# Normalising rows on GpSimd instead of ScalarE in one stage of a decoder layer

## Chip, core and metric

The kernel runs on one core of a Trainium2 chip. The metric is the device time of one launch in microseconds; below, a run is one launch. The engines of the core are called TensorE (PE in profile rows), VectorE (DVE), ScalarE (ACT), GpSimd (POOL) and SyncE (SP, which here only issues DMAs). Each runs its own instructions in order and waits on semaphores for the others.

## What is computed

The reference is a decoder layer on 2048 tokens of width 512: self-attention with fake-quantised q, k and v, then a second attention block whose projections take fp8 inputs, then a gated feed-forward block; after each a layer normalisation. The part that matters here is the input of the second block:

```python
def _div_clamp_fp8(x, scale):
    y = jnp.clip(x.astype(jnp.float32) / scale, -FP8_MAX, FP8_MAX)
    y = y.astype(jnp.bfloat16).astype(jnp.float32)
    return _fp8_roundtrip(y)

def _ln(x, w, b):
    mu = jnp.mean(x, axis=-1, keepdims=True)
    var = jnp.mean(jnp.square(x - mu), axis=-1, keepdims=True)
    return (x - mu) * jax.lax.rsqrt(var + EPS) * w + b

ln_out = _ln(hidden_states, ln_w, ln_b)
# for q, k, v (x) and qx (the cross query), each with a scale of its own:
xq = _div_clamp_fp8(ln_out, in_scale)
```

## The kernel before

The kernel runs five stages one after the other, with a barrier of all engines between them. `stage1` makes `x1`, 2048 rows of 512. `quantise_inputs` (line 965) is the first part of the second block: it normalises the rows of `x1`, transposes them, scales them with four pairs of column vectors, and rounds three of the four results to the fp8 grid. `attend` (line 1181) follows and reads them back from HBM.

`quantise_inputs` takes the rows in four groups (`NTG`) of 512 (`TG`), each a tile of 128 partitions by `J` = 4 rows by 512, in two buffers `x`. A group goes through these steps, in which n is the group:

- SP loads the rows (`load_rows`, L1006). Groups 0 and 1 are loaded at the start. Group n + 2 is loaded behind the first store of group n.
- VectorE takes mean and variance of each row (`moments`, L1129 and L1133).
- GpSimd makes `rstd` and `shift` = -mean * rstd of them (`inverse_deviation`, L1044 to L1050, four instructions on 128x4), with `half` as the exponent of a power.
- ScalarE writes x * rstd + shift over the rows in place (`normalise`, L1077, four activations of 128x512) and signals `normed`.
- TensorE transposes the rows into PSUM (L1068): 16 transposes, in pairs of buffers.
- Six items per group, that is 24 in all, each half of the columns for one of three results: ScalarE scales twice (`scale`, L1083, 2 x 128x512), VectorE clips (`clip`, L1138, 128x1024 bf16), ScalarE takes a scaled magnitude (`magnitude`, L1098), VectorE rounds with it in two steps of two inputs each (`from_power`, L1144; `back_to_grid`, L1152). The item's `yb` and `c` have three buffers, so ScalarE can be some items ahead of VectorE.
- The fourth result (`scale_cross`, L1083) is scaled by ScalarE between items and rounded in the next stage.
- SP stores each result when its two items are done.

Beside this the stage prepares the first weights of the next one (`W`, a `PairWeights`), in four steps s: VectorE sums and means (`sum_rows`, `mean_rows`, L920 and L928), GpSimd subtracts the mean (`centre`, L935), ScalarE and VectorE split the result (`split_high` L944, `split_low` L953). VectorE's `mean_rows` of step s + 1 waits for `centre` of step s, and all four stand ahead of VectorE's first clip.

The order on each engine is written out by hand. On ScalarE `normalise(0)` comes first. `normalise(n + 1)` comes in front of `scale` of the third item of group n. On VectorE `moments(n + 1)` comes in front of the clip of the second item of group n, and the three steps of an item are run one and two items apart. On GpSimd `inverse_deviation(0)`, the four `centre` and the other `inverse_deviation` follow each other. In GpSimd's order nothing else stands in this stage after its identity matrix.

Of the kernel before, what the change touches and what calls it, by code (L numbers as in the profile page):

```python
# [26 lines left out]
ALU = mybir.AluOpType  # L27
ACT = mybir.ActivationFunctionType
# [18 lines left out]
def wait(eng, sem, value):  # L47

    if isinstance(value, int) and value <= 0:
        return  # L50
    eng.wait_ge(sem, value)
# [27 lines left out]
def identity(nc, pool, ap, sem, n0):  # L79

    nc.gpsimd.memset(ap, 0.0).then_inc(sem, 1)
    pool.wait_ge(sem, n0 + 1)
    nc.gpsimd.affine_select(out=ap, in_=ap, compare_op=ALU.not_equal, fill=1.0, base=0,
                            pattern=[[-1, P]], channel_multiplier=1).then_inc(sem, 1)
# [766 lines left out]
NTG = TOK // TG  # L851
# [113 lines left out]
def quantise_inputs(nc, x_d, cols_d, xs_d, y3_d, W):  # L965


    EPS, J = 1e-5, TG // P
    K, BUF, H = 4, 3, KB // 2
    HB = TG // SEQ  # L970
    with ExitStack() as ctx:
        m = Mem(nc, ctx, "qi")
        x = [m.sb(f"x{i}", [P, J, D]) for i in range(2)]
# [4 lines left out]
        ve, rstd, half = m.sb("ve", [P, J]), m.sb("rstd", [P, J]), m.sb("half", [P, J])  # L978
        nmu, shift = m.sb("nmu", [P, J]), m.sb("shift", [P, J])
# [8 lines left out]
        stats_ready, mv_ready, ve_ready, nmu_ready, rstd_ready, shift_ready = (  # L988
            m.sem(n) for n in ("stats_ready", "mv_ready", "ve_ready", "nmu_ready", "rstd_ready", "shift_ready"))
        normed, xT_done = m.sem("normed"), m.sem("xT_done")  # L990
# [10 lines left out]
        @block.sync  # L1001
        def _(sp):
            def load_rows(n):
                if n >= 2:
                    sp.wait_ge(xT_done, KB * (n - 1))
                sp.dma_start(x[n % 2][:, :, :], x_v[n]).then_inc(loaded[n % 2], 16)  # L1006

            def store(n, i):
                sp.wait_ge(quantised, n * PER + (i + 1) * H)
                for b in range(HB):  # L1010
                    sp.dma_start(xs_d[0, HB * n + b, :, i, :, :], xo[:, i, :, b * SEQ:(b + 1) * SEQ]).then_inc(xo_out[i], 16)

            def store_cross(n):
                sp.wait_ge(y3_ready, n + 1)
                for b in range(HB):
                    sp.dma_start(y3_d[HB * n + b], y3[:, n % 2, :, b * SEQ:(b + 1) * SEQ]).then_inc(y3_out[n % 2], 16)

            load_rows(0)
            sp.dma_start(cols[:, :, :], cols_d).then_inc(consts, 16)
            W.load_scales(sp)  # L1020
            for s in range(KB):
                W.load(sp, s)
            load_rows(1)
            for n in range(NTG):
                for i in range(K - 1):
                    store(n, i)
                    if i == 0 and n + 2 < NTG:
                        load_rows(n + 2)
                store_cross(n)
            for i in range(K - 1):  # L1030
                sp.wait_ge(xo_out[i], 16 * HB * NTG)
            for i in range(2):
                sp.wait_ge(y3_out[i], 16 * HB * NTG // 2)

        @block.gpsimd
        def _(pool):
            identity(nc, pool, ident[:, :], ident_ready, 0)
            nc.gpsimd.memset(half[:, :], -0.5).then_inc(ident_ready, 1)
            pool.wait_ge(ident_ready, 3)

            def inverse_deviation(n):
                pool.wait_ge(mv_ready, n + 1)
                wait(pool, normed, n)
                nc.gpsimd.tensor_scalar(ve[:, :], mv[:, :, 1], EPS, None, ALU.add).then_inc(ve_ready, 1)  # L1044
                nc.gpsimd.tensor_scalar(nmu[:, :], mv[:, :, 0], -1.0, None, ALU.mult).then_inc(nmu_ready, 1)
                pool.wait_ge(ve_ready, n + 1)
                nc.gpsimd.tensor_tensor(rstd[:, :], ve[:, :], half[:, :], ALU.pow).then_inc(rstd_ready, 1)
                pool.wait_ge(nmu_ready, n + 1)
                pool.wait_ge(rstd_ready, n + 1)
                nc.gpsimd.tensor_tensor(shift[:, :], nmu[:, :], rstd[:, :], ALU.mult).then_inc(shift_ready, 1)  # L1050

            inverse_deviation(0)
            for s in range(KB):
                W.centre(pool, s)
            for n in range(1, NTG):
                inverse_deviation(n)

        @block.tensor
        def _(pe):
# [11 lines left out]

        @block.scalar
        def _(act):
            def normalise(n):
                act.wait_ge(shift_ready, n + 1)
                for j in range(J):
                    last = nc.scalar.activation(x[n % 2][:, j, :], x[n % 2][:, j, :], ACT.Identity, bias=shift[:, j:j + 1],  # L1077
                                                scale=rstd[:, j:j + 1])
                last.then_inc(normed, 1)

            def affine(dst, n, i, k):
                act.wait_ge(xT_done, n * KB + k + 1)
                return nc.scalar.activation(dst, xT_ps[KB * (n % 2) + k][:, :], ACT.Identity, bias=a_b[:, i, k:k + 1],  # L1083
                                            scale=a_w[:, i, k:k + 1])

            def scale(q):
                n, i, h = ITEMS[q]
                if q >= BUF:
                    act.wait_ge(t_ready, q - BUF + 1)
                for a in range(2):  # L1090
                    last = affine(yb[:, q % BUF, a, :], n, i, 2 * h + a)
                last.then_inc(y_ready, 1)

            def magnitude(q):
                act.wait_ge(yb_ready, q + 1)
                if q >= BUF:
                    act.wait_ge(quantised, q - BUF + 1)
                nc.scalar.activation(c[:, q % BUF, :, :], yb[:, q % BUF, :, :], ACT.Abs, scale=2.0 ** 20).then_inc(c_ready, 1)  # L1098

            def scale_cross(n, k):  # L1100
                if n >= 2:
                    act.wait_ge(y3_out[n % 2], 16 * HB * (n // 2))
                last = affine(y3[:, n % 2, k, :], n, K - 1, k)
                if k == KB - 1:
                    last.then_inc(y3_ready, 1)

            normalise(0)
            act.wait_ge(cols_ready, 2)
            total = len(ITEMS)
            for q in range(total + AHEAD):  # L1110
                if q < total:
                    n, i, h = ITEMS[q]
                    if i == 1 and h == 0 and n + 1 < NTG:
                        normalise(n + 1)
                    scale(q)
                if q >= AHEAD:
                    magnitude(q - AHEAD)
                if q < total:
                    if i >= 1:
                        scale_cross(n, 2 * (i - 1) + h)  # L1120
                    if n == 0 and q < KB:
                        W.split_high(act, q)
# [683 lines left out]
def stage2(nc, A, x1, cat_d):  # L1806
    xs_d = nc.dram_tensor("xs", (2, NB, P, 3, KB, SEQ), F32, kind="Internal").ap()
    y3_d = nc.dram_tensor("y3", (NB, P, KB, SEQ), BF16, kind="Internal").ap()
    with ExitStack() as ctx:
        W = PairWeights(nc, Mem(nc, ctx, "pw"), A)  # L1810
        quantise_inputs(nc, x1, A["ln_cols"], xs_d, y3_d, W)
        attend(nc, A, xs_d, y3_d, cat_d, W)
# [1089 lines left out]
```

## Time and profile before

| | us |
|---|---|
| runs before | 2797.83, 2800.26, 2804.76 (median 2800.26) |
| the profiled execution | 2808.52 |
| its span, first to last instruction | 2806.7 |
| the quantising stage in it, first `bn_stats` to last `back_to_grid` | 378.27 to 488.06, 109.8 |
| the stage before, last step of VectorE | 368.64 |
| the next stage, first matmul | 498.44 |

All rows are of the one profiled execution; times in them are microseconds from the start of its span, durations with "mean ns" are in nanoseconds. A row of instructions has its start, its duration, engine, line, operation, output and inputs, their shapes, and in square brackets the idle time of that engine in front of it with what ended it. Durations of neighbouring instructions of one engine overlap by some 0.08 us, as each begins while the last one drains.

### The profile page before, as it was taken

What the parts mean: (1) busy time and instruction counts of PE and PEld (TensorE: products, weight loads), DVE (VectorE), ACT (ScalarE), POOL (GpSimd) and SP (SyncE); (2) the same over time, 40 slices, a digit from 0 to 9 for tenths busy, and PEclk for the clock granted to TensorE, in tenths of its full rate; (3) what the DMA queues carried; (4) which work ended last, traced back from release to release, by engine and by line L of the source; (5) the groups of instructions that cost most, each with busy time, mean ns of one, the idle gap of its engine ahead of it and who ended that gap; (6) DMA issues with size and microseconds to landing.
All of it is one profiled execution on the core that took longest, in us unless ns stands there. A gap on an engine that the chain in (4) does not pass through costs nothing. (4 is left out here: it accounts for less than half of the span.)

```text
span 2806.7 us, 45173 instructions
## 1 busy us (share of the span) xinstructions
PE 2482.8 (88%) x15672; PEld 2101.9 (75%) x15672; DVE 1873.3 (67%) x3012; ACT 1563.4 (56%) x3866; POOL 1110.1 (40%) x1224
## 2 busy tenths in 40 slices
PE   5788721799999999999999969995999799999998
PEld 4555510698989888888888858874999688888886
DVE  4788867588898888776766669773999732121222
ACT  3799957477777776676766644232777612121211
POOL 3344320467676666565555500342333311111111
PEclk6899965899999999999999979997999899999999
DMA  4211135645454544343333134434321141212112
GB/s 150 103 46 46 39 121 184 213 155 169 157 169 149 173 151 141 108 128 113 104 106 99 36 102 158 109 102 136 97 81 47 24 152 60 105 61 105 60 60 90
DMA packets 209793, 309.46 MB, mean 110 GB/s; under 512 B 46401, under 2 KB 137153, under 8 KB 201025
## 3 DMA queue, kind: packets, MB, share of 16 engines
q1 hardware_dynamic: 209568, 306.58, 33.1%
q8 instruction: 127, 2.08, 0.3%
q14 instruction: 98, 0.79, 0.1%
HBM read 236.09 MB, written 70.45 MB: 109 GB/s over the span
## 5 line engine op out<-in xcount | busy, mean ns | idle before, releaser
L2661 POOL TENSOR_TENSOR s_a_r<-s_a_f,s_a_r 128x512 fp32r<-128x512 f32 x64 | 82.6, 1291 | 458.9 <-ACT s_a_r L2740 458.9
L1373 PE MATMUL at_pq_ps<-pw_w_hi,at_xq 128*128 128x512 f32 x512 | 215.2, 420 | 50.3 <-DMA at_xq<-xs 40.1
L1542 ACT ACTIVATE at_e<-at_s_ps,at_nmax 128x256 f32<-128x256 f32 x512 | 237.2, 489 | 5.2 <-DVE at_nmax L1731 5.2
L2823 DVE TENSOR_TENSOR s_a_f<-s_g_s,s_u_ps 128x512 f32<-128x512 f32 x64 | 44.0, 687 | 286.2 <-PE s_u_ps L2692 264.3
L1617 POOL TENSOR_TENSOR at_q_rs<-at_q_var,at_half 128x4 f32<-128x4 f32 x128 | 128.8, 1006 | 252.6 <-DVE at_q_var L1687 252.6
L1552 ACT CAST at_pT_hi<-at_pT_ps 128x1024 fp32r<-128x1024 f32 x128 | 130.4, 1019 | 176.3 <-PE at_pT_ps L1456 176.3
L1731 DVE TENSOR_REDUCE at_nmax<-at_s_ps 128x4 f32<-128x1024 f32 x128 | 156.6, 1224 | 82.9 <-PE at_s_ps L1439 77.4
L1373 PE MATMUL at_pq_ps<-pw_w_lo,at_xq 128*128 128x512 f32 x512 | 205.2, 401 | 0.0
L1624 POOL TENSOR_TENSOR at_k_rs<-at_k_var,at_half 128x2 f32<-128x2 f32 x128 | 145.9, 1140 | 149.3 <-DVE at_k_var L1694 149.2
L2681 PE MATMUL s_g_ps<-ff_xT,s_w 128*128 128x512 f32 x768 | 192.0, 399 | 9.5 <-DVE s_w L2751 9.5
L2692 PE MATMUL s_u_ps<-ff_xT,s_w 128*128 128x512 f32 x768 | 189.1, 395 | 0.0
L2736 ACT ACTIVATE s_g_s<-s_g_ps 128x512 f32<-128x512 f32 x64 | 38.5, 601 | 253.7 <-PE s_g_ps L2687 253.7
L2681 PEld LDWEIGHTS s_g_ps<-ff_xT,s_w 128*128 128x128 f32 x768 | 145.8, 190 | 44.9 <-DVE s_b_w L2808 9.7
L2706 PE MATMUL s_d_ps<-s_w,s_a_r 128*128 128x512 f32 x768 | 177.0, 389 | 0.0
L1754 DVE TENSOR_TENSOR at_pT_lo<-at_pT_ps,at_pT_hi 128x1024 fp32r<-128x1024 f32 x128 | 156.0, 1219 | 27.5 <-ACT at_pT_hi L1552 27.5
L1396 PE MATMUL at_pkv_ps<-pw_w_hi,at_xkv 128*128 128x512 f32 x512 | 171.7, 396 | 1.2 <-DVE at_kn L1713 1.2
L2692 PEld LDWEIGHTS s_u_ps<-ff_xT,s_w 128*128 128x128 f32 x768 | 144.4, 188 | 34.4
L1646 POOL TENSOR_TENSOR at_q_lo<-at_q_f,at_q_hi 128x512 fp32r<-128x512 f32 x128 | 167.2, 1306 | 0.2
L2706 PEld LDWEIGHTS s_d_ps<-s_w,s_a_r 128*128 128x128 f32 x768 | 144.2, 188 | 30.5
L1746 DVE TENSOR_TENSOR at_pn<-at_e,at_rden 128x1024 f32<-128x1024 f32 x128 | 156.3, 1221 | 2.3
L1373 PEld LDWEIGHTS at_pq_ps<-pw_w_hi,at_xq 128*128 128x128 f32 x512 | 98.0, 191 | 70.5 <-issue 52.7
L1439 PE MATMUL at_s_ps<-at_k_hi,at_q_hi 128*128 128x256 f32 x512 | 150.4, 294 | 0.0
(295 smaller groups left out, 7780.1 us busy)
## 6 DMA issues: line engine op xcount, KB each, us to landing
at_xkv<-xs SPq DMA_DIRECT2D x64, 1024.0 KB, 5.0
at_xq<-xs SPq DMA_DIRECT2D x64, 512.0 KB, 3.9
ff_xT<-xnT SPq DMA_DIRECT2D x32, 1024.0 KB, 6.7
cat<-at_cat SPq DMA_DIRECT2D x128, 128.0 KB, 1.8
s_yb<-cat SPq DMA_DIRECT2D x64, 256.0 KB, 2.7
xs<-qi_xo SPq DMA_DIRECT2D x24, 512.0 KB, 3.7
s_raw<-in_wproj SPq DMA_DIRECT2D x32, 256.0 KB, 3.0
xnT<-s_xT SPq DMA_DIRECT2D x16, 512.0 KB, 4.0
```

The source lines that it names most:

```text
L1373: last = nc.tensor.matmul(pq_ps[j][:, :], xq[d % NX][:, k, tok], w[:, par, k, 0:QC], start=(k == 0 and y == 0), stop=(k == KB - 1 and y == 1))
L1396: last = nc.tensor.matmul(pkv_ps[:, :], xkv[d % NKV][:, i - 1, k, tok], w[:, par, k, QC:WC], start=(k == 0 and y == 0), stop=(k == KB - 1 ...
L1439: last = nc.tensor.matmul(s_ps[:, i, :], q[u][:, i * P:(i + 1) * P], k[:, keys], start=(a == 0), stop=(a == 2))
L1542: last = nc.scalar.activation(e[u][:, i, :], s_ps[:, i, :], ACT.Exp, bias=nmax[u][:, i:i + 1], accum_out=den[u][:, i:i + 1])
L1624: nc.gpsimd.tensor_tensor(k_rs[:, j, :], k_var[:, j, :], half[:, 0:2], ALU.pow).then_inc(k_scaled, 1)
L1646: nc.gpsimd.tensor_tensor(q_lo[u][:, :], q_f[u][:, :], f32(q_hi[u][:, :]), ALU.subtract).then_inc(q_ready[u], 1)
L1731: nc.vector.tensor_reduce(nmax[u][:, :], s_ps[:, :, :], axis=AX.X, op=ALU.max, negate=True).then_inc(max_ready, 1)
L1746: nc.vector.tensor_tensor(pn[u][:, :, :], e[u][:, :, :], rden[u][:, :].unsqueeze(2).to_broadcast([P, 4, KEYS]), ALU.mult).then_inc(p_ready, 1)
L1754: nc.vector.tensor_tensor(pT_lo[:, :, :, :].rearrange("p a i c -> p (a i c)"), pT_ps[:, :, :, :].rearrange("p a i c -> p (a i c)"), f32(pT ...
L2681: nc.tensor.matmul(g_ps[u % 2][:, :], w[0][y][:, k, cols], xT[z][:, k, :], start=(k == 0 and i == 0), stop=False)
L2692: last = nc.tensor.matmul(u_ps[u % 2][:, :], w[1][y][:, k, cols], xT[z][:, k, :], start=(k == 0 and i == 0), stop=(k == KB - 1 and i == 2))
L2706: last = nc.tensor.matmul(d_ps[j][:, :], a_r[y][:, f, j * P:(j + 1) * P], w[2][z][:, f, :], start=(f == 0 and i == 0), stop=(f == FB - 1 a ...
```

## The change

GpSimd's order gets `normalise(n)` behind each `inverse_deviation(n)`: four `tensor_scalar` on 128x512 float32, in place, x * rstd + shift with both taken per row from SBUF. ScalarE's function of that name goes with its two calls. `normed` is signalled once per group as before, from GpSimd. All waits of other engines stay.

```diff
@@ GpSimd @@
+            def normalise(n):
+                pool.wait_ge(shift_ready, n + 1)
+                for j in range(J):
+                    last = nc.gpsimd.tensor_scalar(x[n % 2][:, j, :], x[n % 2][:, j, :], rstd[:, j:j + 1], shift[:, j:j + 1],
+                                                   ALU.mult, ALU.add)
+                last.then_inc(normed, 1)
+
             inverse_deviation(0)
+            normalise(0)
             for s in range(KB):
                 W.centre(pool, s)
             for n in range(1, NTG):
                 inverse_deviation(n)
+                normalise(n)
@@ ScalarE @@
-            def normalise(n):
-                act.wait_ge(shift_ready, n + 1)
-                for j in range(J):
-                    last = nc.scalar.activation(x[n % 2][:, j, :], x[n % 2][:, j, :], ACT.Identity, bias=shift[:, j:j + 1],
-                                                scale=rstd[:, j:j + 1])
-                last.then_inc(normed, 1)
-
...
-            normalise(0)
             act.wait_ge(cols_ready, 2)
...
                     n, i, h = ITEMS[q]
-                    if i == 1 and h == 0 and n + 1 < NTG:
-                        normalise(n + 1)
                     scale(q)
```

## Rows read from the trace of the kernel before

**Rows 1.** The page: its first part, busy time and share by engine.
```profile
PE 2482.8 (88%) x15672; PEld 2101.9 (75%) x15672; DVE 1873.3 (67%) x3012; ACT 1563.4 (56%) x3866; POOL 1110.1 (40%) x1224
```

**Rows 2.** Stretches of the stage: length, busy time by engine, clock, DMA share, GB/s.
```profile
378.27:488.06 109.79, 14.45 (x64) 13.04 (x64) 87.02 (x134) 82.99 (x116) 18.12 (x20) 0.53 0.47 163
389.13:416.27 27.14, 4.32 (x21) 3.68 (x19) 21.24 (x35) 25.35 (x39) 5.00 (x5) 0.56 0.23 77
416.27:441.96 25.69, 3.67 (x16) 3.27 (x16) 18.82 (x27) 18.16 (x26) 3.51 (x4) 0.57 0.50 167
441.96:468.01 26.05, 3.68 (x16) 3.28 (x16) 18.93 (x28) 19.29 (x27) 3.51 (x4) 0.50 0.45 158
468.01:488.06 20.05, 0.00 (x0) 0.00 (x0) 19.44 (x22) 15.68 (x21) 0.00 (x0) 0.50 0.67 234
447.71:468.01 20.30, 3.68 (x16) 3.28 (x16) 13.47 (x18) 16.36 (x23) 3.51 (x4) 0.50 0.38 129
392.27:416.27 24.00, 3.46 (x16) 3.22 (x16) 18.14 (x28) 22.21 (x34) 3.29 (x4) 0.57 0.25 87
```

**Rows 3.** Waits from 380 to 490 us: in total, times, longest.
```profile
ACT qi_x L1077 <- POOL qi_shift L1050: 37.4, 4, 21.3
DVE qi_yb L1138 <- ACT qi_yb L1083: 15.9, 3, 5.6
```

**Rows 4.** Timeline, last group's normalising, VectorE and ScalarE.
```profile
444.92 2.46 DVE L1129 BATCH_NORM_STATS2 qi_st<-qi_x 128x6 f32<-128x512 f32 x4
455.94 0.43 DVE L1138 TENSOR_SCALAR qi_yb<-qi_yb 128x1024 bf16<-128x1024 bf16 x1 [5.57 <-ACT qi_yb L1083]
451.65 2.92 ACT L1077 ACTIVATE qi_x<-qi_x,qi_shift,qi_rstd 128x512 f32<-128x512 f32 x4 [6.76 <-POOL qi_shift L1050]
```

**Rows 5.** Timeline, start of the stage, GpSimd, ScalarE and VectorE.
```profile
383.72 1.47 POOL L935 TENSOR_TENSOR pw_raw<-pw_raw,pw_w_means 128x768 f32<-128x768 f32 x1 [0.47 <-DVE pw_w_means L928]
383.28 2.93 ACT L1077 ACTIVATE qi_x<-qi_x,qi_shift,qi_rstd 128x512 f32<-128x512 f32 x4 [21.31 <-POOL qi_shift L1050]
387.54 1.56 ACT L1083 ACTIVATE qi_yb<-qi_xT_ps,qi_a_b,qi_a_w 128x512 bf16<-128x512 f32 x2 [1.33 <-PE qi_xT_ps L1068]
389.13 0.43 DVE L1138 TENSOR_SCALAR qi_yb<-qi_yb 128x1024 bf16<-128x1024 bf16 x1
```

**Rows 6.** GpSimd's one-input instructions elsewhere: by line (min/median/max ns), by group (mean ns).
```profile
L482 POOL TENSOR_SCALAR s_xT_hi<-s_xT x16: 1485/1686/1700, 62.4 to 312.3; 128x512 fp32r<-128x512 f32 x16
L2203 POOL TENSOR_SCALAR s_p_n<-s_e_f,s_rden x64: 920/923/1052, 1961.1 to 2223.2; 128x256 f32<-128x256 f32 x64
...
L1632 POOL CAST at_q_hi<-at_q_f 128x512 fp32r<-128x512 f32 x128 | 78.4, 613 | 0.0
```

**Rows 7.** Timeline: a GpSimd `tensor_tensor` and VectorE's two-input operation, beside it and alone.
```profile
1053.91 3.37 POOL L1659 TENSOR_TENSOR at_craw<-at_craw,at_c_hi 128x1024 f32<-128x1024 f32 x1
1055.07 3.30 DVE L1773 SCALAR_TENSOR_TENSOR at_y3t<-at_y3c,at_y3t 128x1024 f32<-128x1024 bf16 x1
604.25 1.22 DVE L1773 SCALAR_TENSOR_TENSOR at_y3t<-at_y3c,at_y3t 128x1024 f32<-128x1024 bf16 x1
```

**Rows 8.** Timeline: a GpSimd `tensor_scalar` and a VectorE operation, beside it and alone.
```profile
85.50 1.49 POOL L482 TENSOR_SCALAR s_xT_hi<-s_xT 128x512 fp32r<-128x512 f32 x1
85.52 0.87 DVE L742 TENSOR_SCALAR s_q_f<-s_q_f 128x512 f32<-128x512 f32 x1
75.03 0.43 DVE L742 TENSOR_SCALAR s_q_f<-s_q_f 128x512 f32<-128x512 f32 x1
```

**Rows 9.** Timeline of a later stage: statistics, then the last of GpSimd's four small operations.
```profile
1786.43 0.18 DVE L2030 BATCH_NORM_AGGREGATE s_mv<-s_st 128x2 f32<-128x6 f32 x1
1791.05 0.19 POOL L1926 TENSOR_TENSOR s_shift<-s_nmu,s_rstd 128x1 f32<-128x1 f32 x1
```

**Rows 10.** The last load of rows: SP's issue, and all four loads' time to landing.
```profile
437.14 0.82 SPq L1006 DMA_DIRECT2D qi_x<-x  x1
DMA to landing us min/median/max: 6.0/6.9/8.5
```

## The prediction

> **What bounds the kernel now.** The change touches one stage of one core's program, so I read the page first for the whole, then one table of stretches for that stage, then its waits, and last single instructions. The page [rows 1] shows three busy engines, TensorE foremost, over 2806.7 us. That is an average over the whole kernel and says little here: in the quantising stage, from VectorE's first `bn_stats` at 378.27 to its last step at 488.06, the table [rows 2] shows VectorE busy 87.0 us of 109.8, ScalarE 83.0, GpSimd 18.1 and TensorE 14.5. No engine fills the stage, so look for what they wait on. The stage works through four groups of 512 rows (n = 0 to 3), six items each. I cut it at VectorE's clip of the first item of each group, at 389.13, 416.27, 441.96 and 468.01, into three stretches that each contain a `normalise(n + 1)` and a last one without [rows 2]. The last stretch is nearly full: 19.44 busy of 20.05. The three others take 27.14, 25.69 and 26.05 for 21.24, 18.82 and 18.93 of VectorE work, that is 5.9, 6.9 and 7.1 us idle.
>
> The waits [rows 3] say why: ScalarE stood 37.4 us in four waits for `shift` from GpSimd (21.3 of it before its first instruction of the stage), and VectorE 15.9 us in three waits for ScalarE's next `yb`. ScalarE runs in order. Its `normalise(n + 1)` sits in front of `scale` of the same group's third item, which needs nothing of group n + 1. For the last group [rows 4]: VectorE has the statistics done at about 447.7, where its second clip begins (the stretch from 447.71 in [rows 2] starts there), GpSimd needs some 3.8 us for `shift`, ScalarE then normalises from 451.65 for 2.92 us, and only afterwards fills the `yb` for which VectorE has stood idle 5.57 us before its clip at 455.94.
>
> **Removed.** Sixteen activations leave ScalarE: four blocks of four, 2.9 us each (the last and the first in [rows 4, 5]), and with them the wait for `shift` in front of each. With the blocks gone ScalarE's work in the first stretch is 25.35 - 2.93 = 22.4 us, in the next two 15.3 and 16.4 [rows 2], below VectorE's in the last two and 1.2 above it in the first; so VectorE becomes the bound in all once the cost below is added to it.
>
> **Added: sixteen GpSimd instructions.** No row shows a GpSimd `tensor_scalar` with two operations and two per-row pointers on 128x512. The nearest: one operation with an immediate on 128x512 takes 1.49 us, one operation with a pointer on 128x256, half the size, takes 0.92 [rows 6], so 1.84 at most for the whole. Below it stands the plain cast of 128x512 with 0.61 [rows 6], which does no arithmetic; above, if a second operation costs as much again as the first does over a cast, 1.49 + 0.88 = 2.37. I take 1.49, the same opcode and the same size, and keep 0.61 and 2.37 as ends.
>
> **What these instructions cost VectorE.** The two engines disturb each other. A GpSimd `tensor_tensor` that took 3.37 us began at 1053.91 and ended at 1057.28; VectorE's two-input operation issued at 1055.07 took 3.30 instead of 1.22, ending 1.1 us after GpSimd did [rows 7]: it had waited out the whole GpSimd instruction. The new instruction is a `tensor_scalar`, though, and there the row is milder: at 85.50 GpSimd's 1.49 us `tensor_scalar` began 0.02 us ahead of VectorE's operation of the usual 0.43 us, which took 0.87 and was done at 86.39, while GpSimd worked on to 86.99 [rows 8]. So it held VectorE up for 0.44 us, not for 1.49. Where it is GpSimd that has to wait, it shows in its own length: the sixteen of that line range from 1.49 to 1.70 [rows 6]. VectorE's operations of this stage are nearly all two-input ones, so I charge it 0.45 us per new instruction, 1.8 us per group; whole-instruction blocking is the upper bound (6.0 us per group), none at all the lower.
>
> The Trainium skill (SBUF — State Buffer, "Who interferes with whom") says that VectorE operations with two SBUF inputs or in a 2-port mode contend with GpSimd, and that whoever issues first keeps the shared pair for the whole instruction. By that rule the sum below would be rival B's. The `tensor_tensor` row agrees with it; the `tensor_scalar` row, with 0.44 of 1.49 us, does not.
>
> **Start of the stage.** GpSimd's order changes: `normalise(0)` comes ahead of the four weight-centring steps (`W.centre`), and VectorE's `mean_rows` of the next step, in front of its first clip, waits for each of those. Before, `shift` is ready by 383.28, when ScalarE starts on it, the first centring starts at 383.72 after a 0.47 us wait, and clip 0 comes at 389.13 [rows 5]. With 4 x 1.49 = 6.0 us in between, less the 0.4 that it waited anyway, the centring starts 5.6 us later and so does clip 0. ScalarE's first `yb` (done 2.9 us after the normalise ends, at 389.1 before [rows 5]) comes 3.0 us later and hides behind that. Cost: +5.6 us, with nothing to cover it.
>
> **The three stretches.** Each becomes VectorE's work plus the hold: 21.24 + 1.8 = 23.0 in place of 27.14, 18.82 + 1.8 = 20.6 in place of 25.69, 18.93 + 1.8 = 20.7 in place of 26.05: -4.1, -5.1, -5.3. That needs the new chain to stay hidden. From the end of the statistics: four small GpSimd operations, 4.6 us when VectorE does not pause (1786.6 to 1791.24 in a later stage with the same operations [rows 9]); 4 x 1.49 = 6.0; transposes and the first `yb`, 2.9; together 13.5. Its cover is five items of VectorE work, 13.47 us [rows 2] plus the hold, 15.3. Each new instruction can in addition wait for one VectorE operation in progress, up to 1.1 us; with half of that, 2.3 in all, the chain is 15.8 and 0.5 late in the second and third stretch. In the first it has 18.14 us of cover [rows 2] and is not late. If the cover is gone, each further microsecond of chain costs one per stretch. The load of the next group's rows, issued on SP at 437.14 and 6.0 to 8.5 us on its way, is needed by `bn_stats` at 444.92 [rows 4, 10]; in the denser stretch VectorE reaches that point about as long after the store that SP issues first, so up to 1 us may show there. I charge nothing for it.
>
> **Unchanged.** Behind `normalise(n)` on GpSimd, from the second group on, stands only the next group's `inverse_deviation`, whose statistics come a stretch later, so the waiting there delays nobody else. The last stretch (20.05), and what follows 488.06: the stores of the last group and the barrier simply come earlier or later. `normed` keeps its count; TensorE and the statistics wait for it as before.
>
> **The sum:** +5.6 - 4.1 - 5.1 - 5.3 + 2 x 0.5 = -7.9, say -8 us. The profiled execution took 2808.52 (2806.7 span and 1.8 around it), 8.3 above the median of the runs, 2800.26. I apply the difference to both: 2800.5 for such a profiled execution, 2792 for the median. Its own range: without the lateness and with no hold 5.6 - 4.7 - 6.9 - 7.1 = -13 (ScalarE's 22.4 then bounds the first stretch), with full lateness (each instruction waits 1.1 us, 2.8 per stretch) -14.5 + 5.6 + 5.6 = -3; I take -12 to -4.
>
> **Rivals.**
> A. The second arithmetic operation costs extra, 1.9 to 2.4 us per instruction. The start then costs 7.2 to 9.2 us, the chain grows by 1.6 to 3.6 and is 2 to 4 us late in two stretches: 7.2 - 14.5 + 4 = -3 up to 9.2 - 14.5 + 8 = +3. For it: the opcode already costs 0.88 over a cast. Against: GpSimd's `tensor_scalar` already takes 1.49 us for one operation where it reads for 0.44 [rows 6, 8], so a second one may hide in what it does anyway. About 2800.
> B. The slower side: GpSimd's `tensor_scalar` keeps VectorE out for its whole length, in the stage where VectorE is the bound. Then the stretches become 21.24 + 6.0, 18.82 + 6.0 and 18.93 + 6.0: 0.1 longer, then 0.9 and 1.1 shorter, and with the start +3.6 us, 2804. In general 16 times the instruction's length less 20.3: it is slower than before above 1.27 us, and beyond +8.4 above 1.79 us (up to +17.6 at 2.37). For it the `tensor_tensor` row, against it the `tensor_scalar` row.
> C. The instruction costs like a cast, 0.61 us, held throughout 0.45. The start costs 2.0, no chain is late: 2.0 - 14.5 = -12.5, 2788. For it the cast row, against it both rows of the same opcode. The Trainium skill (GPSIMD Engine Reference, section 4.1 "Engine selection") says one-input operations on GpSimd are roughly line-rate, which would be this case; the 1.49 us row speaks against it.
>
> **How the numbers follow.** 0.3% is 8.4 us, about what a measurement of this kernel can tell from no change. Forecast 0.45, and it lies on that edge: 0.20 of it beyond -8.4, 0.25 within. A 0.22, all within. B 0.18: 0.05 within, 0.13 beyond +8.4 (a longer two-operation form with full blocking). C 0.15, all faster. Faster 0.35, same 0.52, slower 0.13. The range runs from 2787 (C, and the forecast's -12 or so) to 2807 (B at 1.49 us with a little more, A's upper end inside); outside lie most of B's slower part and a little below.
>
> **What the changed profile would show.** Sixteen GpSimd rows on `qi_x`: 1.5 us undisturbed (A: 1.9 or more, C: 0.6). VectorE's 1.22 us operations beside them: 1.7 (B: 2.7, none held: 1.22). The first clip 5.6 us later than 389.13. No wait of VectorE for `yb` over 1 us in the last two groups. The distance from clip 0 to the stage's last VectorE step: 98.9 before, about 85.4 after (98.9 - 14.5 + 1.0). The prediction is wrong if the new instructions take over 1.8 us, if VectorE is held for more than half of each, or if GpSimd gets no turn between VectorE's operations, so that the chain comes late by more than a microsecond per group.

## The result, and the profile after

The changed kernel takes 2795.26 us (median of 13 runs, 2791.34 to 2798.47) against 2800.89 for the kernel before beside it (13 runs): ratio 0.9977, 95% interval 0.9969 to 0.9986. That is 5.6 us less, within the 0.3% that the prediction set as the bound. 2792 was forecast.

The profiled execution took 2794.9 us, its span 2793.1. The stage runs from 378.39 to 481.80, 103.4 us in place of 109.8: 6.4 of gain, about what the medians show. After the stage this execution is 7.9 us shorter than that of before as well (2793.1 - 492.69, its next stage's first matmul, against 2806.7 - 498.44); the medians don't show that, so I put it down to the two executions and not to the change.

The page's first part, of the kernel after (against [rows 1]):

```profile
PE 2479.1 (89%) x15672; PEld 2098.2 (75%) x15672; DVE 1876.3 (67%) x3012; ACT 1552.5 (56%) x3850; POOL 1148.4 (41%) x1240
```

Sixteen instructions went from ScalarE to GpSimd; GpSimd's busy time grew by 38 us, where 16 x 1.49 = 24 was assumed. The table of stretches, kernel after: the stage, then from first clip to first clip of each group and to the stage's last VectorE step (the columns are those of [rows 2]):

```profile
378.39:481.80 103.41, 14.67 (x64) 13.10 (x64) 89.79 (x134) 72.33 (x100) 55.07 (x36) 0.50 0.51 175
391.76:414.07 22.31, 3.14 (x15) 3.14 (x16) 22.28 (x36) 19.37 (x30) 17.05 (x9) 0.50 0.28 94
414.07:437.61 23.54, 3.36 (x16) 2.96 (x15) 19.78 (x28) 16.39 (x23) 14.46 (x8) 0.50 0.70 240
437.61:461.46 23.85, 3.67 (x17) 3.27 (x17) 19.79 (x26) 16.70 (x23) 14.46 (x8) 0.50 0.45 156
461.46:481.80 20.34, 0.86 (x5) 0.46 (x3) 19.46 (x21) 15.96 (x21) 0.00 (x0) 0.50 0.53 182
```

Read it against [rows 2]. The first stretch is full now: VectorE 22.28 of 22.31. The second and third still have 3.8 and 4.1 us in which VectorE does nothing. The waits from 375 to 490 us, kernel after (against [rows 3]), name the reason:

```profile
PE qi_xT_ps L1077 <- POOL qi_x L1055: 81.6, 4, 20.6
ACT qi_yb L1085 <- PE qi_xT_ps L1077: 39.0, 4, 25.7
DVE qi_yb L1137 <- ACT qi_yb L1085: 7.0, 2, 3.5
DVE pw_w_means L928 <- POOL pw_raw L935: 4.4, 3, 3.2
```

VectorE's waits for `yb` fell from 15.9 us to 7.0, but two of 3.5 us are left where none above 1 was forecast. ScalarE waits for the transposes, and they wait for GpSimd. The line of the new instruction alone, kernel after (duration min/median/max), then single instructions (timeline):

```profile
L1055 POOL TENSOR_SCALAR qi_x<-qi_x,qi_rstd,qi_shift x16: 761/2234/4371, 383.5 to 456.9; 128x512 f32<-128x512 f32 x16
```

```profile
383.48 3.03 POOL L1055 TENSOR_SCALAR qi_x<-qi_x,qi_rstd,qi_shift 128x512 f32<-128x512 f32 x4
386.48 1.47 POOL L935 TENSOR_TENSOR pw_raw<-pw_raw,pw_w_means 128x768 f32<-128x768 f32 x1
388.04 0.17 DVE L928 TENSOR_TENSOR pw_w_means<-pw_w_sums,pw_w_part 128x6 f32<-128x6 f32 x1 [3.21 <-POOL pw_raw L935]
391.76 0.42 DVE L1137 TENSOR_SCALAR qi_yb<-qi_yb 128x1024 bf16<-128x1024 bf16 x1
...
447.92 10.67 POOL L1055 TENSOR_SCALAR qi_x<-qi_x,qi_rstd,qi_shift 128x512 f32<-128x512 f32 x4
...
449.15 1.22 DVE L1143 SCALAR_TENSOR_TENSOR qi_t<-qi_c,qi_yb 128x1024 f32<-128x1024 bf16 x1
450.28 1.63 DVE L1151 SCALAR_TENSOR_TENSOR qi_xo<-qi_c,qi_t 128x1024 f32<-128x1024 bf16 x1
451.83 0.41 DVE L1137 TENSOR_SCALAR qi_yb<-qi_yb 128x1024 bf16<-128x1024 bf16 x1
452.17 1.21 DVE L1143 SCALAR_TENSOR_TENSOR qi_t<-qi_c,qi_yb 128x1024 f32<-128x1024 bf16 x1
453.30 1.62 DVE L1151 SCALAR_TENSOR_TENSOR qi_xo<-qi_c,qi_t 128x1024 f32<-128x1024 bf16 x1
...
459.86 1.57 ACT L1085 ACTIVATE qi_yb<-qi_xT_ps,qi_a_b,qi_a_w 128x512 bf16<-128x512 f32 x2 [5.22 <-PE qi_xT_ps L1077]
461.46 0.43 DVE L1137 TENSOR_SCALAR qi_yb<-qi_yb 128x1024 bf16<-128x1024 bf16 x1 [3.52 <-ACT qi_yb L1085]
```

At the start, with VectorE almost idle, four instructions take 3.03 us: 0.76 each. In the last group four take 10.67. VectorE beside them shows one long `back_to_grid` per item, 1.63 in place of 1.22: GpSimd gets in ahead of that one step, and then not again for a whole item of about 3.0 us. So GpSimd's time here is not its own work but waiting for turns.

### The profile page after: what moved, and what is told of

Its sections match the earlier page's. It is cut to its first block and busy times, and to the rows that moved or that the text cites. A ratio compares the mean times of both kernels' runs of the same rounds, so it can differ in the third digit from the quotient of the medians.

```text
span 2793.1 us, 45173 instructions
## 1 busy us (share of the span) xinstructions
PE 2479.1 (89%) x15672; PEld 2098.2 (75%) x15672; DVE 1876.3 (67%) x3012; ACT 1552.5 (56%) x3850; POOL 1148.4 (41%) x1240
## 5 line engine op out<-in xcount | busy, mean ns | idle before, releaser
L666 ACT ACTIVATE s_e_f<-s_s_ps,s_nmax,s_q_s 128x256 f32<-128x256 f32 x256 | 141.8, 570 | 9.1 <-POOL s_nmax L474 9.0
```

## Experiments

"The changed kernel" is the kernel after; differences are of medians, against the kernel before run beside them unless said otherwise. The excerpts of the edits leave out declarations, added waits and repeated arguments. A block is a group's `normalise` instructions on GpSimd, from the start of the first to the end of the last.

**The start.** Group 0 goes back to ScalarE (`n0_act`):

```diff
-            normalise(0)            # GpSimd
+            act.wait_ge(shift_ready, 1)   # ScalarE, ahead of its items
+            for j in range(J):
+                last = nc.scalar.activation(x[0][:, j, :], ..., scale=rstd[:, j:j + 1])
+            last.then_inc(normed, 1)
```

> As the changed kernel, but the first group's rows are normalised by ScalarE as before; groups 1 to 3 stay on GpSimd. Theory of the start (the first normalise on GpSimd delays the weight centring and VectorE's first clip by 2.5 us, nothing hides it): the first clip comes back to within 0.3 us of 10.9 us after the first bn_stats, and the kernel takes 2.5 us less than the changed one, about 8 us less than before, ratio 0.997. Rival (ScalarE's first scaling, later by the same amount, sets the first clip, so the place of the first normalise is indifferent): the same time as the changed kernel, ratio 0.998 to before.

2789.92 us, ratio 0.9962 (0.9950 to 0.9975), -10.5. The first clip comes 10.86 us after the first `bn_stats`, as before, and not 13.37 as in the changed kernel; the stage takes 101.55, 1.9 less than there. The two waits of 3.5 us for `yb` stay. So the start costs 2.5 us; 0.6 of it is lost again behind the first clip, as there the first stretch is 1.0 us longer than in the changed kernel (23.30 for 22.31) and the second 0.3 shorter. (The two gains over the kernel before differ by 4.9 us, but the two ratios' intervals overlap.)

**Length or number of turns.** The same work in eight instructions of 256 columns per group (`halves`):

```diff
+                    for c0 in (0, D // 2):
+                        part = x[n % 2][:, j, c0:c0 + D // 2]
+                        last = nc.gpsimd.tensor_scalar(part, part, rstd[:, j:j + 1], shift[:, j:j + 1], ALU.mult, ALU.add)
```

> As the changed kernel, but each GpSimd instruction is split into two of 256 columns, 32 in all: the same elements, twice the instructions. Theory of turns (beside VectorE's saturated items a GpSimd instruction gets at the port only once in three VectorE operations, one item of 3.0 us, however short it is): eight turns of 2.5 to 3 us per group, the chain some 10 us longer, VectorE's wait for yb 12 to 14 us in the second and third stretch in place of 3.5, and 3 to 6 in the first: about 20 to 28 us slower than the changed kernel, ratio to before 1.005 to 1.008. Rival (the port is shared by the amount of work, so that length and not number counts): a group's block stays at 10.7 to 12 us and the kernel within 2 us of the changed one.

2800.86 us, ratio 0.9998 (0.9989 to 1.0007): the whole gain is gone, 5.6 more than the changed kernel but far less than expected. The waits and one block of the timeline:

```profile
DVE qi_yb L1138 <- ACT qi_yb L1086: 15.1, 3, 5.4
```

```profile
453.54 11.95 POOL L1057 TENSOR_SCALAR qi_x<-qi_x,qi_rstd,qi_shift 128x256 f32<-128x256 f32 x8
454.76 1.22 DVE L1144 SCALAR_TENSOR_TENSOR qi_t<-qi_c,qi_yb 128x1024 f32<-128x1024 bf16 x1
455.90 1.41 DVE L1152 SCALAR_TENSOR_TENSOR qi_xo<-qi_c,qi_t 128x1024 f32<-128x1024 bf16 x1
```

An instruction of half the size takes 0.55 us alone, yet the first three of a block took 2.7 to 2.8 each, again one per item: while VectorE has work, it is the number of instructions that counts, not their length. (The block of 11.95 us as a whole lies where the rival had it, but by sharing according to length a half would have taken half of 3.0 us, and the time lies beyond the rival's 2 us.) A half holds VectorE's step for 0.19 us (1.41 for 1.22), where a whole one holds it for 0.41. The expectation forgot what ends the lateness: once VectorE has run out of `yb` it stands still, and the last four ran through at 0.55. The lateness limits itself.

**An earlier start of the chain.** The statistics of group n + 1 one item earlier, `mv` in two buffers (`early_moments`):

```diff
-                    if i == 0 and h == 1 and n + 1 < NTG:
+                    if i == 0 and h == 0 and n + 1 < NTG:
                         moments(n + 1)
```

> As the changed kernel, but VectorE takes the next group's statistics one item earlier (in front of the first item's clip, not the second's), with two buffers for mean and variance. Theory of the late chain (each of two stretches is 3.5 us late): one item of 2.6 to 3.0 us more cover, so VectorE's wait for yb falls from 3.5 to below 1 us, and the kernel takes 5 to 6 us less than the changed one, about 11 us less than before, ratio 0.996. Rival (the row load, issued by SP behind the first store of a group, arrives no earlier, and VectorE then stands before the statistics): the wait moves to bn_stats and the gain is under 2 us.

2794.34 us, ratio 0.9977 (0.9968 to 0.9987): no gain over the changed kernel. Its waits:

```profile
DVE qi_st L1128 <- DMA qi_x<-x: 11.5, 3, 8.9
DVE qi_yb L1137 <- ACT qi_yb L1085: 1.8, 1, 1.8
```

The `yb` waits fell from 7.0 to 1.8 us, but `bn_stats` now waits 0.40 and 2.16 for the rows, and with no idle time of VectorE to slip into, the fourth instruction too pays for its turn: the blocks of the last two groups are 11.97 us, 4 x 2.99. The rival held.

**The order alone.** The kernel before, its activations left on ScalarE but moved in front of the fifth item (`act_late`), two in front of the fifth and two of the sixth (`act_spread`), or all in front of the sixth (`act_last`):

```diff
-                    if i == 1 and h == 0 and n + 1 < NTG:
+                    if i == 2 and h == 0 and n + 1 < NTG:    # act_late
                         normalise(n + 1)
-                    if i == 1 and h == 0 and n + 1 < NTG:
-                        normalise(n + 1)
+                    if i == 2 and n + 1 < NTG:               # act_spread
+                        normalise(n + 1, range(2 * h, 2 * h + 2))
-                    if i == 1 and h == 0 and n + 1 < NTG:
+                    if i == 2 and h == 1 and n + 1 < NTG:    # act_last
                         normalise(n + 1)
```

> The kernel before, with ScalarE's normalise of the next group moved from the front of the third item to the front of the fifth: the work stays on ScalarE. Theory of order (what the change gained is the wait in front of the third item, not ScalarE's time): no wait of ScalarE for shift after the first group, no hold of VectorE by GpSimd, no late start; the stretches fall to ScalarE's 25.4 and VectorE's about 19 each, 1.8 + 6 + 6.5 = 14 us less than before, ratio 0.995, faster than the changed kernel by 8 us. Rival (ScalarE's time is what counts: with 16 activations on it ScalarE becomes the bound of the stage): under 6 us less than before, no better than the changed kernel.

> The kernel before, with ScalarE's normalise of the next group cut in two: two of its four instructions in front of the fifth item, two in front of the sixth. Theory of order (ScalarE has time for all sixteen, if none of them stands where VectorE waits behind it): the 1.4 us that VectorE still waits for yb in each later stretch with all four in one place goes, most of the 2.4 us of the first as well; 14 to 15 us less than before, ratio 0.995. Rival (ScalarE is nearly full, so pieces only move the wait): 12 us less than before, the same as with all four in front of the fifth item.

> The kernel before, with ScalarE's normalise of the next group moved to the front of the sixth and last item of the group. Theory of order: the shift is ready long before, so ScalarE does not wait; but the transposes and the next group's first scaling follow directly, so VectorE waits 1 to 2 us per stretch: 10 to 12 us less than before, ratio 0.996. Rival (the later the better, as ScalarE is then further ahead of VectorE): 14 us or more less.

2788.21, 2786.82 and 2787.31 us: ratios 0.9956 (0.9943 to 0.9970), 0.9952 (0.9939 to 0.9966) and 0.9953 (0.9940 to 0.9965), more than twice the gain of the changed kernel without moving any work to another engine. `act_late` gained 12.2 us of the 14 expected; its rival, under 6 because ScalarE's time bounds the stage, is out. The stretches of `act_late`:

```profile
386.94:412.17 25.23, 4.41 (x21) 3.73 (x19) 21.34 (x36) 25.23 (x39) 5.09 (x5) 0.57 0.25 83
412.17:433.02 20.85, 3.67 (x16) 3.27 (x16) 18.65 (x28) 18.14 (x26) 3.80 (x4) 0.50 0.67 227
433.02:454.21 21.19, 3.67 (x16) 3.27 (x16) 18.74 (x27) 19.27 (x27) 3.80 (x4) 0.50 0.50 173
```

The second and third are 4.8 and 4.9 us shorter than in [rows 2]: that is the in-order wait of ScalarE, gone by order alone. What stays is the first stretch, only 1.9 us shorter, where ScalarE is busy for its whole 25.23 us. The three orders differ by less than their intervals, so their times don't tell the theories of `act_spread` and `act_last` from their rivals.

**Both.** Group 0 on ScalarE; of the other groups two instructions on GpSimd and two on ScalarE in front of the fifth item (`hybrid`), or three and one (`hybrid3`). TensorE waits for both:

```diff
+                for j in range(2):           # GpSimd; hybrid3: range(3)
+                    last = nc.gpsimd.tensor_scalar(x[n % 2][:, j, :], ...)
+                last.then_inc(pool_normed, 1)
-                    if i == 1 and h == 0 and n + 1 < NTG:
-                        normalise(n + 1)
+                    if i == 2 and h == 0 and n + 1 < NTG:
+                        normalise(n + 1, range(2, J))        # hybrid3: range(3, J)
```

> Groups 1 to 3 are normalised half by GpSimd (two of four instructions) and half by ScalarE in front of the fifth item; group 0 by ScalarE as before. Theory of turns (one GpSimd instruction per item of 3 us, 0.41 us of VectorE each): GpSimd's share takes 4.6 to 6 us in place of 10.7 and is inside its cover, no wait for yb over 0.6 us in the later stretches, which take 18.9 + 0.8 = 19.7 to 20.3 us; 12 to 14 us less than before, ratio 0.9955. Rival (any GpSimd reading beside VectorE makes the chain late): a wait for yb of 1.5 us or more stays in each later stretch, and the time is that of the kernel with only the first group on ScalarE, 10 us less than before.

> The split kernel with three instead of two of a group's four instructions on GpSimd (ScalarE takes one in front of the fifth item, and all four of group 0). If an instruction costs one VectorE item of 3.0 us: block 4.88 + 3.0 = 7.9 us in the last two groups, VectorE's wait for `yb` 0.4 to 1 us in each, hold 0.4 more per group: 2 us slower than the split in two, 2785 to 2786. If the block in the changed kernel is long for another reason: block 6 to 7 us and no wait over 0.3, 2784.

`hybrid` has the lowest median of all: 2783.41 us, ratio 0.9941 (0.9928 to 0.9953), -16.5, where 12 to 14 less was expected. Its interval overlaps those of the three orders alone; its stage of 94.0 us is 3.4 shorter than the 97.4 of `act_spread` and `act_last`. Its stretches:

```profile
388.78:412.61 23.83, 4.28 (x21) 3.64 (x19) 21.94 (x36) 23.83 (x37) 8.64 (x7) 0.57 0.27 89
412.61:432.06 19.45, 3.65 (x16) 3.28 (x16) 19.16 (x27) 16.77 (x24) 8.68 (x6) 0.50 0.65 219
432.06:451.86 19.80, 3.56 (x16) 3.27 (x16) 19.26 (x27) 17.89 (x25) 8.68 (x6) 0.54 0.60 210
```

VectorE is busy 19.2 of 19.5 and 19.3 of 19.8 us: these stretches are as full as the last. `hybrid3` took 2786.62 (0.9951, 0.9934 to 0.9967): its blocks are 8.95 us, 3 x 2.98, longer than expected, and VectorE waits 1.8 us for `yb` in front of each of the last two groups. The three-turn block is what the turns make; the times of the two kernels lie within each other's intervals.

**What grants a turn.** In `one_port_clip` VectorE's clip is left out; in its place stands a sum over 288 constant columns, an operation of one input and the same length:

```diff
-                nc.vector.tensor_scalar(yb[:, q % BUF, :, :], yb[:, q % BUF, :, :], FP8_MAX, -FP8_MAX, ALU.min, ALU.max
-                                        ).then_inc(yb_ready, 1)
+                nc.vector.tensor_reduce(same_o[:, q:q + 1], same[:, :], axis=AX.X, op=ALU.add).then_inc(yb_ready, 1)
```

> The changed kernel without VectorE's clip: in its place VectorE sums 288 constant columns, an instruction of about the same length with one input. Theory that the clip keeps GpSimd out (of the three VectorE operations of an item, the clip is the one that leaves GpSimd no way in on either of its sides): GpSimd gets in beside it, a group's block falls from 10.7 to 8 us or less, the hold of VectorE's two-input operation from 0.41 to 0.2 or less, and the wait of 3.5 us for yb goes, some 7 us less than the changed kernel. Rival (GpSimd gets one turn per three VectorE operations, whatever they are): block 10.7 us, hold 0.41, the same time as the changed kernel.

2791.36 us, 0.9974 (0.9960 to 0.9989). Its timeline:

```profile
444.60 9.90 POOL L1056 TENSOR_SCALAR qi_x<-qi_x,qi_rstd,qi_shift 128x512 f32<-128x512 f32 x4
...
445.49 0.44 DVE L1138 TENSOR_REDUCE qi_same_o<-qi_same 128x1 f32<-128x288 f32 x1
445.86 1.43 DVE L1143 SCALAR_TENSOR_TENSOR qi_t<-qi_c,qi_yb 128x1024 f32<-128x1024 bf16 x1
447.21 1.21 DVE L1151 SCALAR_TENSOR_TENSOR qi_xo<-qi_c,qi_t 128x1024 f32<-128x1024 bf16 x1
```

The step behind the sum is held for 0.1 to 0.2 us only, from which I read that GpSimd now gets in beside the sum; but it is still one turn per item, 2.8 us each, and the two waits for `yb` stay at 3.4. The first half of the theory held, but the clip's kind is not what limits the turns. `swap_steps` exchanges the two large steps:

```diff
-                if AHEAD <= q < total + AHEAD:
-                    from_power(q - AHEAD)
                 if q > AHEAD:
                     back_to_grid(q - AHEAD - 1)
+                if AHEAD <= q < total + AHEAD:
+                    from_power(q - AHEAD)
```

> The changed kernel with VectorE's two large steps in the other order in each item: clip, `back_to_grid`, `from_power` in place of clip, `from_power`, `back_to_grid`. In the changed kernel GpSimd always gets in behind `from_power`. Theory: its place hangs on the operation; it then gets in behind `from_power` again, now in front of the clip, still once per item (3.0 us per instruction, block 10.7), and the time stays within 3 us of the changed kernel. Rival: the place is the second operation after a clip, whatever that is; then `from_power` is the one that comes out at 1.6 us. A third way: more than one turn per item, block under 8 us, `yb` waits under 1 us, 5 to 7 us faster than the changed kernel.

2790.76 us (0.9964, 0.9952 to 0.9976). Its timeline:

```profile
450.64 0.41 DVE L1137 TENSOR_SCALAR qi_yb<-qi_yb 128x1024 bf16<-128x1024 bf16 x1
450.97 1.21 DVE L1151 SCALAR_TENSOR_TENSOR qi_xo<-qi_c,qi_t 128x1024 f32<-128x1024 bf16 x1
452.11 1.62 DVE L1143 SCALAR_TENSOR_TENSOR qi_t<-qi_c,qi_yb 128x1024 f32<-128x1024 bf16 x1
```

Now `from_power` is the long one: the place moved with the position and not with the operation, as the rival had it; block (10.67) and waits (3.5) are those of the changed kernel, and its interval overlaps that one's. That leaves the number of VectorE instructions between two turns. `split_grid` makes two instructions of each `back_to_grid`, `split_both` of `from_power` too:

```diff
+                for k in range(2):
+                    last = nc.vector.scalar_tensor_tensor(xo[:, i, 2 * h + k, :], c[:, q % BUF, k, :], FP8_SUB, t[q % 2][:, k, :],
+                                                          ALU.max, ALU.subtract)
+                last.then_inc(quantised, 1)
```

> The changed kernel with each `back_to_grid` as two instructions of 512 columns, so that an item has four VectorE instructions instead of three, with nearly the same work (24 more instructions of some 0.06 us: +1.4 us). Theory 1, a waiting GpSimd instruction lets two VectorE instructions pass and gets in ahead of the third: three instructions per turn, of four in an item, so the turn moves through the item, its pitch falls from 3.0 to about 2.4 us, the block from 10.7 to 8.5, the wait for `yb` from 3.5 to about 1.3: 3 us faster than the changed kernel. Theory 2, one turn per item whatever it is made of: block 10.7 or a little more, 1 to 2 us slower than the changed kernel. Theory 3, a turn at every border between two large two-input instructions: two per item, block 6, no wait: 5 us faster.

> As the one before with `from_power` in two instructions as well: five VectorE instructions per item (48 more in all: +2.9 us). Theory 1: three of five per turn, pitch about 2.0 us, block 7.2, wait for `yb` under 0.5: 4 us faster than the changed kernel. Theory 2: block 10.7 or more, 3 us slower than the changed kernel. Theory 3: three turns per item, block under 5, 4 us faster, with up to three held instructions in one item.

2790.41 us (0.9960, 0.9946 to 0.9975) and 2788.11 (0.9949, 0.9933 to 0.9966). With four instructions per item the turn moves through the item, here in `split_grid`:

```profile
446.57 1.63 DVE L1143 SCALAR_TENSOR_TENSOR qi_t<-qi_c,qi_yb 128x1024 f32<-128x1024 bf16 x1
448.12 1.28 DVE L1152 SCALAR_TENSOR_TENSOR qi_xo<-qi_c,qi_t 128x512 f32<-128x512 bf16 x2
449.32 0.83 DVE L1137 TENSOR_SCALAR qi_yb<-qi_yb 128x1024 bf16<-128x1024 bf16 x1
450.08 1.21 DVE L1143 SCALAR_TENSOR_TENSOR qi_t<-qi_c,qi_yb 128x1024 f32<-128x1024 bf16 x1
451.21 1.69 DVE L1152 SCALAR_TENSOR_TENSOR qi_xo<-qi_c,qi_t 128x512 f32<-128x512 bf16 x2
```

First `from_power` is held, then, two short steps later, the clip (0.83 for 0.42), then one of the next two short steps (a row of x2 shows only their sum). Two pass, the third is held. With five, in `split_both`:

```profile
443.22 7.97 POOL L1055 TENSOR_SCALAR qi_x<-qi_x,qi_rstd,qi_shift 128x512 f32<-128x512 f32 x4
...
444.51 1.70 DVE L1154 SCALAR_TENSOR_TENSOR qi_xo<-qi_c,qi_t 128x512 f32<-128x512 bf16 x2
446.13 0.41 DVE L1137 TENSOR_SCALAR qi_yb<-qi_yb 128x1024 bf16<-128x1024 bf16 x1
446.47 1.69 DVE L1144 SCALAR_TENSOR_TENSOR qi_t<-qi_c,qi_yb 128x512 f32<-128x512 bf16 x2
448.08 1.69 DVE L1154 SCALAR_TENSOR_TENSOR qi_xo<-qi_c,qi_t 128x512 f32<-128x512 bf16 x2
```

The block is 7.97 us in place of 10.67, and VectorE's waits for `yb` are gone from the view. In these stretches theory 1 holds in kind: a waiting GpSimd instruction gets its turn ahead of about the third VectorE instruction, so shorter VectorE instructions bring it sooner. The stage takes 98.35 us, 5.1 less than in the changed kernel, in spite of 48 instructions more. Its sizes were 0.8 to 1.1 us short in the blocks (7.2 and 8.5 expected, 7.97 and 9.58 measured), and in `split_grid` the wait was 1.7, not 1.3.

The count of two does not hold everywhere. In the first stretch, where the weights' `split_low` (L953) stands between the items, the changed kernel's own trace shows another pattern:

```profile
400.40 1.53 DVE L953 SCALAR_TENSOR_TENSOR pw_w_lo<-pw_raw,pw_w_scale,pw_w_hi 128x512 fp32r<-128x512 f32 x3
400.65 10.23 POOL L1055 TENSOR_SCALAR qi_x<-qi_x,qi_rstd,qi_shift 128x512 f32<-128x512 f32 x4
401.85 0.42 DVE L1137 TENSOR_SCALAR qi_yb<-qi_yb 128x1024 bf16<-128x1024 bf16 x1
402.19 1.22 DVE L1143 SCALAR_TENSOR_TENSOR qi_t<-qi_c,qi_yb 128x1024 f32<-128x1024 bf16 x1
403.32 1.21 DVE L1151 SCALAR_TENSOR_TENSOR qi_xo<-qi_c,qi_t 128x1024 f32<-128x1024 bf16 x1
404.46 2.25 DVE L953 SCALAR_TENSOR_TENSOR pw_w_lo<-pw_raw,pw_w_scale,pw_w_hi 128x512 fp32r<-128x512 f32 x3
```

The block's first instruction takes 4.37 us, the longest of the sixteen: no step is held until the second row of L953 (2.25 for 1.53), after five steps that began while it waited. So a turn can come later than in front of the third step, and the rule is one of VectorE's unbroken sequence of items, not of every neighbour.

## Why the prediction was right or wrong

**Right.** ScalarE's in-order wait was most of what the second and third stretch lost: order alone gives 4.8 and 4.9 us back in `act_late`. In the first it gives 1.9, and the changed kernel 4.8: there ScalarE's time counted too, as the prediction had it (22.4 us after, VectorE the bound), and VectorE did become the bound (22.28 of 22.31). The hold of VectorE was 0.41 us per instruction (1.63 against 1.22) for 0.45 forecast from [rows 8]. The sum came out 1.5 us off in the stage (-6.4 for -7.9), but two misses that partly cancel stand behind that, so its closeness is in part luck.

**Wrong: the length.** "I take 1.49, the same opcode and the same size": it was 0.76, near rival C's cast of 0.61; two operations with pointers take half of one with an immediate to another type. The start cost 2.5 us for the 5.6 forecast (3.1 better), as `n0_act` shows on its own. The Trainium skill (GPSIMD Engine Reference, section 4.1 "Engine selection") has one-input operations roughly at line-rate; 0.76 beside VectorE's 0.43 for a one-input 128x512 [rows 8] agrees better than the 1.49 that the prediction set against it. C's second half, that no chain is late, failed.

**Wrong: the turns.** "Each new instruction can in addition wait for one VectorE operation in progress, up to 1.1 us; with half of that, 2.3 in all, the chain is 15.8 and 0.5 late in the second and third stretch." It waited for about two whole ones and the rest of a third. The block came to 10.7 us, not 6.0 + 2.3, with instructions half as long as assumed, and VectorE waited 3.5 us in each of two stretches, not 0.5; from the first clip to the stage's last step it took 90.0 us, not 85.4. The second and third stretch gained 2.15 and 2.2 us where 4.6 and 4.8 were forecast (5.0 worse). The prediction named this case, a chain late by more than a microsecond per group, as its last sign of being wrong, and that sign came; the size it did not see. The first stretch had the cover that it was given (18.14 us) and gained 4.8 for 4.1, since VectorE's busy time there grew by 1.0 us (21.24 to 22.28), not by 1.8.

**Left over.** The last stretch was called unchanged and grew by 0.3 (20.34 for 20.05), with VectorE's work in it the same (19.46 for 19.44); why was not tried. In sum: -3.1 - 0.7 + 5.0 + 0.3 = +1.5, the stage's distance from the forecast.

**The other rivals.** A fell with the length, and B with the hold of 0.41 of 0.76 us. The Trainium skill (SBUF — State Buffer, "Who interferes with whom") says that who issues first keeps the shared pair for the whole instruction and the other fully blocks. The trace agrees in part: GpSimd did not get in beside VectorE's large steps, while VectorE lost 0.41 of a GpSimd instruction's 0.76 us, and in `halves` 0.19 of 0.55. Both are some 0.35 us less than the whole instruction, so by these two lengths VectorE loses all but a fixed part, and not a half.

## What to carry to other kernels

Work moved to GpSimd beside a busy VectorE is priced by turns: count its instructions, give each about three VectorE instructions (here 3.0 us for 0.76 of work), and make few large ones. Before moving work off an engine that waits in order, try that work a few instructions later on the same engine: here it was worth twice the move, and splitting the work between both gave the shortest stage. An isolated row gives an instruction's work; only a row from beside the same neighbours gives its time.

## What the runs showed of the hardware that was not expected

A GpSimd `tensor_scalar` with two operations and two per-row pointers on 128x512 float32 takes 0.76 us, half of the one-operation form in [rows 6] that writes another type; which of the differences makes that was not tried. While VectorE runs items without a gap, a waiting GpSimd instruction lets two VectorE instructions pass and goes ahead of the third: 3.0 us per turn with items of three, block 9.58 and 7.97 with four and five. That it is two is read from these arrangements and from no counter. With other steps between the items it was as many as five, and in `one_port_clip` it ran, as far as the holds show, beside the second; what decides it stays open. Of the instruction's length VectorE lost all but some 0.35 us (an estimate from 0.41 of 0.76 and 0.19 of 0.55). When VectorE idles, GpSimd gets in at once (four instructions at 0.55 each in `halves`), so a late chain shortens itself.
